# Two transformer blocks on 8 cores: the values of cross-attention groups multiplied two groups at a time instead of four

## Chip, cores and metric

The kernel runs on one Trainium2 chip, on all 8 cores. The batch of 32 sequences is divided: each core computes 4 sequences from input to output, and no core talks to another. The metric is the device time in microseconds of the slowest core.

## What is computed

The input is x (32 sequences x 100 tokens x 256), a conditioning vector per sequence, and a context of 361 tokens x 192 per sequence. Two transformer blocks run one after the other. Block 0 has 16 heads of 16 features, block 1 has 16 heads of 64 features with rotary positions. Each block is self-attention, cross-attention to the context, and an MLP. Everything is float32. Cut to what the change touches:

```python
sim  = einsum('bhid,bhjd->bhij', q, k) * HD ** -0.5   # 100 queries x 361 context tokens per head
attn = softmax(sim)
out  = einsum('bhij,bhjd->bhid', attn, v)             # the product with the values
x    = x + (out @ W_out + b_out)
```

## The kernel before

Every engine has its own program, written out by hand, and all of them walk the same list of **groups** (`Schedule.ORDER`). A group is one head of cross-attention or four heads of self-attention, for one sequence. There are 160: block 0 has 4 groups per sequence for self-attention and 16 for cross-attention, and block 1 the same. In order, groups 0 to 15 are self-attention of block 0 (sequences 0 to 3), 16 to 63 cross-attention of block 0 (sequences 0, 1, 2), 64 to 71 self-attention of block 1 (0, 1), 72 to 87 cross-attention of block 0 (3), 88 to 103 cross-attention of block 1 (0), 104 to 111 self-attention of block 1 (2, 3), and 112 to 159 cross-attention of block 1 (1, 2, 3).

PE goes over the groups two at a time. **Round n**, with n even, is this, in this order:

1. `scores` (line 1381): the products query by key of groups n and n+1, into two PSUM banks. They must wait until ScalarE has taken the exponentials of groups n-2 and n-1 out of these banks (`prob_ready`).
2. `transposes` (line 1413): the probabilities of groups n-2 and n-1 turned into PSUM (`turned`).
3. the dense steps that `TIMETABLE` gives for n and n+1: projections, weight products, MLP. A timetable found beforehand says at which n each stands, as `cv/1/3/2` at 149 (value projection of the context, block 1, sequence 3, tile 2) or `n2/1/3/0` at 156.
4. `values` (line 1449): the products probabilities by values of groups n-4 and n-3, into the one bank `features_out`.

In the trace round n begins with its burst of score matmuls (line 1409); round 16 begins at 79.33 us, round 158 at 457.53 us. ScalarE and VectorE do the same round in orders of their own: VectorE takes the maxima of the scores (line 1018), copies turned probabilities (line 1026) and then does its dense steps; ScalarE takes the exponentials (line 976), copies turned probabilities (line 986) and then does its dense steps. GpSimd does the rotary rotation (lines 766 and 767), among others.

`VALUE_GROUPS` (line 62) says how many groups' values are multiplied in one batch. For cross-attention it is 4, so `values` returns at once in every second round and does all four groups in the other. The lines that matter in `values`:

```python
batch = range(n + 1 - VALUE_GROUPS[kind], n + 1)
if (g + 1) % len(batch):
    return
...
if in_part == len(batch) - 1 and part:
    pe.wait_ge(dve_done, DVES[normalised(part - 1)])
for m in batch:
    e, count = plan.copied[m]
    pe.wait_ge(probT_ready[e], count)
...
    pe.wait_ge(act_done, ACTS["cv", L, s, 1 if L == 0 else p * NM + NM - 1])
for m in batch[::2]:
    for products in zip(value_products(m), value_products(m + 1)):
```

So the first batch of a part waits for two things besides the copied probabilities. A **part** is what one filling of `features_out` holds: a sequence's 16 heads in block 0, half of them (8 cross groups) in block 1. The bank must have been read by VectorE's normalisation of the part before it (steps `n1` and `n2`, line 1149), and ScalarE must have copied the projected values of this part out of PSUM (step `cv`, line 941).

Of the kernel before, what the change touches and what calls it, by code (L numbers as in the profile page):

```python
# [58 lines left out]
SWAP = [(p + 16) % 32 for p in range(32)]  # L59
SELF_HEADS = 4  # L60
HEADS_OF = {"self": SELF_HEADS, "cross": 1}
VALUE_GROUPS = {"self": 2, "cross": 4}
KEYS_OF = {"self": N, "cross": M}
PARTS = [1, 2]
STAGE_PARTS = 2
# [316 lines left out]
def two_blocks(nc, a, out):  # L382
    plan = Schedule()
    NG = len(plan.groups)
    with ExitStack() as ctx:
# [241 lines left out]
        with nc.Block() as block:  # L627
# [589 lines left out]
            def _(pe):  # L1217
# [231 lines left out]
                def values(n):  # L1449

                    L, kind, s, g = plan.groups[n]
                    batch = range(n + 1 - VALUE_GROUPS[kind], n + 1)
                    if (g + 1) % len(batch):
# [116 lines left out]
```

## Time and profile before

| | us |
|---|---|
| median of 3 runs | 489.01 (488.82 to 498.86) |
| the profiled execution | 488.2 |
| its span, slowest core (4) | 486.3 |
| spans of the other cores | 480.0 to 486.2 |

| engine | busy us | share of the span |
|---|---|---|
| PE (matmul) | 434.9 | 89% |
| PE weight load | 348.2 | 72% |
| VectorE (DVE) | 285.4 | 59% |
| ScalarE (ACT) | 286.7 | 59% |
| GpSimd (POOL) | 194.9 | 40% |

The profile is one execution, taken on the slowest core. The ends of matmuls are modelled, so this text times PE work from the start of one burst to the start of the next. "Idle before" in a row is the time that the engine stood idle ahead of the instruction, with the instruction that ended the wait. Of the span, 486.3 us, some 1.9 us are missing to the execution's own 488.2 us; they lie outside the first and last instruction.

### The profile page before, as it was taken

What the parts mean: (1) busy time and instruction counts of PE and PEld (TensorE: products, weight loads), DVE (VectorE), ACT (ScalarE), POOL (GpSimd) and SP (SyncE); (2) the same over time, 40 slices, a digit from 0 to 9 for tenths busy, and PEclk for the clock granted to TensorE, in tenths of its full rate; (3) what the DMA queues carried; (4) which work ended last, traced back from release to release, by engine and by line L of the source; (5) the groups of instructions that cost most, each with busy time, mean ns of one, the idle gap of its engine ahead of it and who ended that gap; (6) DMA issues with size and microseconds to landing.
All of it is one profiled execution on the core that took longest, in us unless ns stands there. A gap on an engine that the chain in (4) does not pass through costs nothing.

```text
span 486.3 us, 10298 instructions; the slowest of 8 cores (480.0 to 486.3 us)
## 1 busy us (share of the span) xinstructions
PE 434.9 (89%) x3536; PEld 348.2 (72%) x3536; DVE 285.4 (59%) x731; ACT 286.7 (59%) x938; POOL 194.9 (40%) x234
## 2 busy tenths in 40 slices
PE   0899899998799987997799969989998899999997
PEld 0788687666578875776678758677777677777786
DVE  2155443766342673674888257459879986757721
ACT  1156865776675536654666455676575668676722
POOL 4002013252520386232776316845525846445300
PEclk9989978999889998998999989999999999999999
DMA  7970001941200003010000051000001000000000
GB/s 199 299 224 3 10 2 50 328 151 49 68 22 0 2 1 118 1 32 1 1 2 1 1 181 32 1 2 1 1 3 31 1 1 2 1 1 1 2 18 18
DMA packets 11062, 22.65 MB, mean 47 GB/s; under 512 B 4016, under 2 KB 7328, under 8 KB 9604
## 3 DMA queue, kind: packets, MB, share of 16 engines
q1 hardware_dynamic: 11012, 22.00, 15.2%
q8 instruction: 30, 0.49, 0.4%
q14 instruction: 20, 0.16, 0.1%
HBM read 21.58 MB, written 0.41 MB: 45 GB/s over the span
## 4 chain that ended last, share of the span: by engine, by line
PE 60%; ACT 13%; DVE 11%; issue 7%; POOL 5%; DMA 3%; SPq 1%; ACTq 0%; DVEq 0%; POOLq 0%
PE dense L1220 36%; PE score L1409 9%; PE turned L1423 7%; ACT arena L976 6%; PE features_out L1472 6%; DVE arena L1018 3%; DVE arena L1091 2%; POOL arena L766 2%; POOL arena L767 2%; DMA arena<-in_wada 2%; ACT arena L826 1%; DVE arena L1093 1%; PE dense L1284 1%; SPq L631 1%; PE dense L1341 1%
## 5 line engine op out<-in xcount | busy, mean ns | idle before, releaser
L1220 PE MATMUL dense<-arena 128*128 128x200 f32 (+7 forms) x928 | 200.2, 367 | 17.5 <-DMA arena<-in_wada 13.5
L1220 PEld LDWEIGHTS dense<-arena 128*128 128x128 f32 (+3 forms) x928 | 155.0, 192 | 44.2 <-issue 21.8
L976 ACT ACTIVATE arena<-score,arena 100x361 f32<-100x361 f32 (+1 forms) x256 | 112.9, 459 | 53.4 <-DVE arena L1018 53.0
L1018 DVE TENSOR_REDUCE arena<-score 100x1 f32<-100x361 f32 (+1 forms) x160 | 78.7, 533 | 45.1 <-PE score L1409 44.6
L766 POOL TENSOR_TENSOR arena<-arena 128x361 f32<-128x361 f32 (+1 forms) x56 | 59.4, 1060 | 71.5 <-DVE arena L1093 69.3
L1423 PE MATMUL turned<-arena 100*128 100x100 f32 (+2 forms) x512 | 65.3, 267 | 0.0
L1423 PEld LDWEIGHTS turned<-arena 100*128 100x128 f32 (+2 forms) x512 | 50.8, 151 | 18.4 <-issue 17.1
L767 POOL TENSOR_TENSOR arena<-arena 128x361 f32<-128x361 f32 (+1 forms) x56 | 60.2, 1076 | 4.4
L1409 PE MATMUL score<-kc,q_split 64*100 64x362 f32 x384 | 48.2, 356 | 13.6 <-ACT arena L976 10.6
L754 POOL TENSOR_TENSOR arena<-arena 100x1 f32<-100x1 f32 (+1 forms) x28 | 17.7, 631 | 101.6 <-DVE arena L1049 101.2
L1472 PE MATMUL features_out<-arena 128*64 128x100 f32 (+5 forms) x1024 | 52.9, 258 | 0.9 <-DVE arena L1149 0.9
L976 ACT ACTIVATION_READ_ACCUMULATOR arena<-score,arena 100x1 f32 x256 | 53.6, 209 | 0.0
L1472 PEld LDWEIGHTS features_out<-arena 128*64 128x64 f32 (+5 forms) x1024 | 42.7, 125 | 12.6 <-issue 6.8
L1091 DVE TENSOR_TENSOR arena<-arena 128x361 f32<-128x361 f32 (+1 forms) x56 | 37.4, 668 | 24.3 <-ACT arena L826 20.8
L986 ACT COPY arena<-turned 128x300 f32<-128x300 f32 (+1 forms) x78 | 33.3, 427 | 27.4 <-PE turned L1423 27.3
L1409 PEld LDWEIGHTS score<-kc,q_split 64*100 64x100 f32 x384 | 27.3, 164 | 28.1 <-ACT arena L976 16.4
L1157 DVE TENSOR_TENSOR arena<-dense,arena 100x256 f32<-100x256 f32 x40 | 16.8, 420 | 41.7 <-PE dense L1220 41.5
L782 POOL COPY arena<-arena 100x512 f32<-100x512 f32 (+1 forms) x24 | 13.6, 566 | 64.1 <-DVE arena L1039 32.9
L826 ACT ACTIVATE arena<-dense 128x361 f32<-128x361 f32 (+1 forms) x56 | 27.1, 492 | 18.5 <-PE dense L1220 11.4
L1026 DVE COPY arena<-turned 128x300 f32<-128x300 f32 (+1 forms) x82 | 37.6, 476 | 0.7 <-PE turned L1423 0.7
L1220 PE MATMUL dense<-ctx_split,ck_split 128*128 128x362 f32 x160 | 34.1, 344 | 1.6 <-DVE ctx_split L1141 1.6
L1220 PE MATMUL dense<-cv_split,ctx_split 128*128 128x512 f32 (+1 forms) x120 | 33.5, 412 | 1.2 <-ACT arena L826 0.7
(69 smaller groups left out, 432.4 us busy)
## 6 DMA issues: line engine op xcount, KB each, us to landing
arena<-in_w_f SPq DMA_DIRECT2D x4, 1024.0 KB, 12.9
arena<-in_ctxT SPq DMA_DIRECT2D x4, 270.8 KB, 12.4
arena<-in_wada SPq DMA_DIRECT2D x1, 1024.0 KB, 11.0
arena<-in_wmod SPq DMA_DIRECT2D x1, 1024.0 KB, 12.5
arena<-in_w_q SPq DMA_DIRECT2D x1, 1024.0 KB, 7.6
arena<-in_w_k SPq DMA_DIRECT2D x1, 1024.0 KB, 10.2
arena<-in_w_v SPq DMA_DIRECT2D x1, 1024.0 KB, 13.9
arena<-in_w_o SPq DMA_DIRECT2D x1, 1024.0 KB, 16.9
```

What stands on the lines that cost most here:

```text
L766: then_wait(nc.gpsimd.tensor_tensor(runs, runs, repeat(cos[:, 0:n], shape), ALU.mult))
L767: nc.gpsimd.tensor_tensor(dst, dst, swapped[:, ri % ROPE_SLOTS, 0:reps * n], ALU.add).then_inc(pool_done, 1)
L826: return nc.scalar.activation(dst, dense_bank(step)[:, 0:reps * n], ACT.Copy, scale=SCALE[1] if kind in ("q", "q2") else 1.0)
L976: ins = nc.scalar.activation(prob[:, n % PROBS, k * keys:(k + 1) * keys], score[0:N, n % SCORE_BANKS, k * keys:(k + 1) * keys], ACT.Exp, b ...
L986: nc.scalar.copy(probT[0:p, n % TURNED_PROBS, 0:width], turned[0:p, n % TRANSPOSE_BANKS, 0:width])\
L1018: nc.vector.tensor_reduce(negmax[:, n % PROBS, 0:heads], score[0:N, n % SCORE_BANKS, 0:heads * keys].rearrange("p (h k) -> p h k", h=heads ...
L1026: nc.vector.tensor_copy(probT[0:p, n % TURNED_PROBS, 0:width], turned[0:p, n % TRANSPOSE_BANKS, 0:width])\
L1091: then_wait(nc.vector.tensor_tensor(sw.rearrange("p (r n) -> p r n", n=n), dst.rearrange("p (r n) -> p r n", n=n), repeat(sin[:, 0:n], [P, ...
L1220: mm = nc.tensor.matmul(out_, stationary, moving, start=(n == 0), stop=(n == len(pairs) - 1))
L1409: mm = nc.tensor.matmul(acc, query, key, start=start, stop=stop)
L1423: mm = nc.tensor.transpose(turned[0:mn, n % TRANSPOSE_BANKS, t * N:(t + 1) * N], prob[:, n % PROBS, m0:m0 + mn], ident[0:N, 0:N])
L1472: mm = nc.tensor.matmul(acc, vals, probs, start=start, stop=stop)
```

## The change

```diff
-VALUE_GROUPS = {"self": 2, "cross": 4}
+VALUE_GROUPS = {"self": 2, "cross": 2}
```

One number changes. `values` now goes to work in every round of a cross-attention stretch, on two groups. The matmuls are the same ones, in the same order among themselves: the same 12 instructions for each two groups. What moves is the first half of each batch, the values of groups n-6 and n-5, which before stood in round n and now stand at the end of round n-2, ahead of the scores of round n. There are 128 cross groups, so before there were 32 batches of four and now there are 64 batches of two. The self-attention groups keep their batches of two. The waits at the head of `values` move with the first batch of each part: `normalised(part - 1)` and `cv` are now waited for two groups earlier. The timetable of the dense steps, the buffers and all other engines' programs stay as they are.

## Rows read from the trace of the kernel before

**Rows 1.** The page: PE's busy time, and the chain that ended last by engine.

```profile
PE 434.9 (89%) x3536; PEld 348.2 (72%) x3536; DVE 285.4 (59%) x731; ACT 286.7 (59%) x938; POOL 194.9 (40%) x234
PE 60%; ACT 13%; DVE 11%; issue 7%; POOL 5%; DMA 3%; SPq 1%; ACTq 0%; DVEq 0%; POOLq 0%
```

**Rows 2.** PE's waits: line, releaser, us in total, times, longest.

```profile
PE score L1409 <- ACT arena L976: 12.1, 20, 1.5
```

**Rows 3.** PE's timeline: start, us, instructions. Batches of values and the scores behind.

```profile
345.36 0.91 PE L1472 MATMUL features_out<-arena 100*64 100x100 f32 x16
346.20 0.73 PE L1409 MATMUL score<-kc,q_split 64*100 64x362 f32 x6
...
400.85 1.26 PE L1472 MATMUL features_out<-arena 128*64 128x100 f32 x24
402.03 0.74 PE L1409 MATMUL score<-kc,q_split 64*100 64x362 f32 x6
```

**Rows 4.** PE's timeline: the scores that begin rounds 36, 38, 40, 42.

```profile
108.32 0.74 PE L1409 MATMUL score<-kc,q_split 64*100 64x362 f32 x6 [0.16 <-ACT arena L976]
...
111.91 0.73 PE L1409 MATMUL score<-kc,q_split 64*100 64x362 f32 x6
...
114.49 0.74 PE L1409 MATMUL score<-kc,q_split 64*100 64x362 f32 x6
...
117.24 0.73 PE L1409 MATMUL score<-kc,q_split 64*100 64x362 f32 x6 [1.33 <-ACT arena L976]
```

**Rows 5.** Stages: window, us, busy us (instructions) by engine, PE clock, DMA.

```profile
79.00:131.00 52.00, 46.44 (x482) 33.75 (x476) 31.48 (x77) 36.04 (x118) 19.45 (x24) 1.00 0.46 145
131.00:205.00 74.00, 67.95 (x526) 53.31 (x526) 34.87 (x90) 43.55 (x156) 30.77 (x33) 0.93 0.09 27
205.00:360.00 155.00, 141.98 (x1123) 113.91 (x1118) 104.95 (x272) 90.79 (x279) 76.28 (x81) 0.98 0.07 20
360.00:405.00 45.00, 40.63 (x334) 33.02 (x333) 39.26 (x100) 30.04 (x86) 28.57 (x30) 1.00 0.03 10
405.00:441.00 36.00, 33.02 (x261) 27.00 (x259) 24.27 (x56) 26.31 (x62) 17.99 (x20) 1.00 0.01 1
441.00:464.00 23.00, 22.55 (x222) 17.66 (x221) 14.79 (x38) 17.45 (x50) 7.28 (x9) 1.00 0.01 2
```

**Rows 6.** The same view of a shorter stage, in round 50.

```profile
131.40:136.40 5.00, 4.92 (x40) 3.93 (x40) 1.35 (x3) 2.57 (x9) 1.69 (x3) 0.50 0.39 105
```

**Rows 7.** PE's timeline: round 50, its scores, its values and the next scores.

```profile
131.48 1.23 PE L1409 MATMUL score<-kc,q_split 64*100 64x362 f32 x6 [1.33 <-ACT arena L976]
...
134.17 2.21 PE L1472 MATMUL features_out<-arena 128*32 128x100 f32 x24
136.32 1.23 PE L1409 MATMUL score<-kc,q_split 64*100 64x362 f32 x6
```

**Rows 8.** The chain that ended last, in time: first and last of 12 POOL pieces.

```profile
173.82 1.04 POOL arena L766
...
187.55 1.03 POOL arena L767
```

**Rows 9.** PE's timeline: scores of rounds 150, 156, 158, then the turning of round 160.

```profile
444.61 0.74 PE L1409 MATMUL score<-kc,q_split 64*100 64x362 f32 x6
...
454.66 0.74 PE L1409 MATMUL score<-kc,q_split 64*100 64x362 f32 x6
...
457.53 0.74 PE L1409 MATMUL score<-kc,q_split 64*100 64x362 f32 x6
...
460.06 0.75 PE L1423 MATMUL turned<-arena 100*128 100x100 f32 x6
```

**Rows 10.** ACT's timeline: steps cv/1/3/2 and cv/1/3/5.

```profile
444.71 0.59 ACT L941 COPY arena<-dense 105x512 f32<-105x512 f32 x1 [1.21 <-PE dense L1220]
...
457.76 0.61 ACT L941 COPY arena<-dense 105x512 f32<-105x512 f32 x1
```

**Rows 11.** DVE's timeline: step n2/1/3/0.

```profile
457.99 0.57 DVE L1149 TENSOR_TENSOR arena<-features_out,arena 128x400 f32<-128x400 f32 x1 [0.76 <-ACT arena L875]
```

## Prediction

> **What bounds the kernel now.** I read the page first: PE is busy 434.9 us, 89% of the span, and carries 60% of the chain that ended last, with ScalarE and VectorE at 13% and 11% of it [rows 1]. So PE is the bound in most places, but not in all, and a change that only moves PE work pays or costs according to the place. The stages show where: between 79 and 464 us PE stands idle in every stage, 5.6 us of the first 52, 3.0 of the 36 from 405, but only 0.45 of the last 23 [rows 5]. The list of waits names the cause: scores wait for exponentials 20 times, 12.1 us in all and at most 1.5 at once [rows 2].
>
> That wait is the loop that matters: scores of round n, maxima on VectorE, exponentials on ScalarE, scores of round n+2. The timeline shows its least period. Round 40 has neither dense steps nor values and still takes 117.24 - 114.49 = 2.75 us, of which PE waits 1.33. Round 38 has values and no dense step and takes 2.58. Round 36 has dense steps and no values and takes 3.59 without a wait at its end [rows 4]. So a round lasts 2.6 to 2.75 us at least. The reader should see the pattern: call the rounds without cross values *light* and those with four groups' values *heavy*. Dense steps were put into light rounds, and in the first stages many heavy rounds have none.
>
> **The move, and its price.** Nothing is removed. 32 light rounds get a batch of 12 matmuls and 32 heavy rounds lose 12 of their 24. A batch of 24 takes 402.03 - 400.85 = 1.18 us, a self-attention batch of 16 takes 346.20 - 345.36 = 0.84 [rows 3]. The slope is 0.34 / 8 = 0.043 us an instruction, and 1.18 - 24 x 0.043 = 0.16 is left over for each batch, however long. So two batches of 12 cost more than one of 24: a light round gets 12 x 0.043 + about 0.12 = 0.63 us (I take less than 0.16, as the passage from dense steps to scores that it replaces costs something too), and a heavy round loses 12 x 0.043 = 0.53, rounded up for its shorter drain. The bounds of the passage are 0 and 0.16; over the 21 light rounds below that pay at all, that is 2.5 us down and 0.8 up.
>
> **Light rounds, +9.9.** I went over all 32 in PE's timeline with the chain beside it.
> - Seven (28, 40, 48, 64, 84, 120, 128) end in a wait longer than 0.63, so the batch fills idle time, as in round 40 [rows 4]. Cost 0; if that cover were gone, 0.63 each.
> - Four more (44, 60, 136, 140) lie beside another chain that ends later: in 60 the rotation on GpSimd, 12 pieces one after the other from 173.82 to 188.58 [rows 8], in the others ScalarE's staging of weights or its dense steps. Cost 0.
> - Twelve (24, 32, 36, 56, 88, 100, 104, 116, 124, 132, 148, 156) end without a wait, on PE's side of the chain, like round 36 [rows 4]: 12 x 0.63 = 7.6.
> - Eight (20, 52, 76, 80, 92, 96, 144, 152) have a wait shorter than the batch close by, or slack on one side: about half, 8 x 0.28 = 2.2.
> - Round 160 is the tail; its two batches stand one behind the other, with one more passage: 0.1.
>
> **Heavy rounds, -7.4.** Nineteen save nothing, as they are at the loop's period (38 and 42 at 2.6) or have a wait behind them already, which grows. Twelve (22, 54, 58, 66, 78, 102, 118, 122, 126, 130, 134, 150) have dense steps and no wait: -6.4. In round 50 PE runs at the lower clock, 0.50 of full speed [rows 6]; its 24 matmuls take 2.15 us [rows 7], and half of that, -1.0, goes.
>
> **New waits, +1.9.** At the head of each part the waits come a round earlier. For most parts the released step is done long before. In two rounds it is not. In round 148 the new batch would start at 444.61, when the scores of round 150 start now [rows 9]; it needs cv/1/3/2, whose copy ends at 444.71 + 0.59 = 445.30 [rows 10]. With 0.1 to be released: 0.8 us. In round 156 it would start at 457.53 [rows 9], and needs cv/1/3/5, ending at 458.37 [rows 10], and n2/1/3/0, ending at 457.99 + 0.57 = 458.56 [rows 11]: 1.1 us. Behind the waiting matmul on PE stand the next scores, so VectorE's maxima and ScalarE's exponentials are late next. In the last stage PE has no idle time that would take this up [rows 5], and in round 158 the loop leaves none: scores at 457.53, turning of their round's predecessors at 460.06 [rows 9], 2.5 us, though the batch of values shrinks. So these two come out in full.
>
> **The sum.** 9.9 - 7.4 + 1.9 = +4.4 us. By stage: +1.7 (79 to 131), -1.8 (to 205), +2.0 (to 360), -0.9 (to 405), +0.3 (to 441), +3.1 (to the end). Against the profiled execution, 488.2, that gives 492.6; the median of the runs shown is 0.8 above it, so I forecast 493.5.
>
> **The clock.** Before round 50 PE waits 1.33 us ahead of its scores [rows 7], and then runs 5 us at 0.50 of full speed, 1.2 GHz [rows 6]. If rounds 46 to 50 were filled more evenly and the clock stayed up, the 5 us of work would take 2.5; 1.0 of that is already in the sum, so 1.5 more would come off, and the forecast would be 492.0. The Trainium skill (TensorE: Matmul & The Clock Gate, Part 1) says that the throttled state is the default and that sustained activity releases it; by that rule an even filling speaks for this gain. I leave it out of the sum: the waits of this place are for exponentials, whose period the change doesn't shorten.
>
> **The rivals.**
> - *Light rounds pay and heavy rounds don't* (the forecast reversed in its second term). For it: VectorE is busy 39.3 of the 45 us from 360 [rows 5], so in a heavy round the maxima or a rotation may be late as soon as PE is earlier. Against it: those rounds end without a wait of PE. All twelve lost: 493.5 + 6.4 = 500, slower by over 2%.
> - *The new waits spread.* Seven parts of block 1 now wait a round earlier. If each cost about the 1 us of the two that I found, 5 more: 498.5. Against it: in the other five the release comes well ahead of PE, or lies beside another chain, but a delayed ScalarE moves it.
> - *Evening out wins* (the other side). The loop gets room in the light rounds, so ScalarE and VectorE work off their dense steps there, and the next heavy rounds begin with less behind them. It decides if more than 4.4 of the light rounds' 9.9 us are covered; with all of it covered, 493.5 - 9.9 = 483.6; with half, 488.5. For it: the 20 waits for exponentials [rows 2]. Against it: the dense steps stand in the light rounds already, and the last stage is full.
> - *Nothing happens*, gains and losses cancel: 489. It needs the sum to miss by 4.4 without a mechanism of its own, or the heavy rounds to be worth more.
>
> **How the numbers follow.** Forecast 0.5, with its own range from 490 to 497 (the bounds of the passage, and half of the eight partly covered rounds either way). Heavy rounds give nothing, wholly or for the most part: 0.15. Waits spread: 0.1. Evening out: 0.15. Nothing: 0.1. The range that leaves out 2 in 10 reaches from 487 to 500.5. A measurement of this kernel tells 2%, 9.8 us, from no change: under 479.2 is faster, over 498.8 slower. Only the first two rivals reach that on the slow side, and not always: 0.19. The fast side needs more than all the light rounds' cost covered: 0.02.
>
> **What the profile would show.** Score-to-score periods of round 36 type up from 3.59 to 4.2, of round 40 type unchanged at 2.75 with PE's wait down from 1.33 to about 0.7, of heavy rounds without dense steps unchanged at 2.6. PE's waits for exponentials ahead of scores: more of them, behind the heavy rounds. 64 batches of 12, each some 0.63 us from start to next burst. New waits of values for ScalarE line 941 at round 148 and for VectorE line 1149 at round 156, 0.8 and 1.1 us. The stretch from the scores of round 148 to the end longer by 3 us. The forecast would be wrong if the light rounds' periods don't grow, or if the heavy ones with dense steps don't shrink.

## The result, and the profile after

| | us |
|---|---|
| before, median of 6 runs | 488.91 (486.71 to 498.86) |
| after, median of 6 runs | 506.61 (494.55 to 528.72) |
| ratio after / before | 1.0138, 95% interval 1.0096 to 1.0179 |

The kernel became slower by about 1.4%, so within 2%. The two medians can't be set against each other: in most runs of the kernel after, some cores ran a long stretch at a lower granted clock, and the ratio leaves such runs out. At 488.9 us it gives 495.7; the forecast of 493.5 was a ratio of 1.0092, just under the interval, and 495.7 lies inside the forecast's range of 490 to 497.

The page after describes core 2, one of those cores. Its busy time can't be compared with 434.9 us [rows 1] as it stands; the third row says why, with an 8 (a granted clock of 0.8 of full speed) in every slice from 88 to 202 us.

```profile
PE 458.4 (91%) x3536; PEld 362.3 (72%) x3536; DVE 284.6 (56%) x731; ACT 287.5 (57%) x938; POOL 195.1 (39%) x234
PE 70%; ACT 10%; DVE 8%; issue 5%; DMA 3%; POOL 2%; SPq 1%; DVEq 0%; ACTq 0%; POOLq 0%
PEclk9968866888888888998999989999999999999999
```

Two cores of the kernel after, span and mean granted clock:

```profile
core 2: 504.1 us, clock 0.917
core 4: 491.6 us, clock 0.972
```

Before, core 4 took 486.3 us at 0.965. All that follows, up to the experiments, compares core 4 with core 4: +5.3 us. PE's waits there (line waited for, total, times, longest) answer to [rows 2], 12.1 us in 20:

```profile
PE score L1409 <- ACT arena L976: 13.3, 22, 1.6
PE score L1409 <- POOL arena L767: 2.9, 2, 1.8
PE features_out L1472 <- DVE arena L1149: 2.1, 3, 1.0
PE dense L1220 <- ACT arena L826: 1.6, 2, 0.9
PE features_out L1472 <- ACT arena L941: 0.8, 1, 0.8
```

The stages, with windows cut where the same rounds start, answer to [rows 5]:

```profile
79.15:134.17 55.02, 48.97 (x482) 34.87 (x478) 31.45 (x77) 36.23 (x119) 20.58 (x25) 0.97 0.46 137
134.17:204.53 70.36, 64.34 (x518) 49.62 (x516) 34.58 (x90) 43.07 (x154) 29.70 (x32) 1.00 0.09 29
204.53:360.01 155.48, 141.56 (x1110) 112.62 (x1109) 102.84 (x269) 90.03 (x277) 75.64 (x81) 0.98 0.08 20
360.01:403.46 43.45, 39.33 (x321) 31.57 (x319) 38.15 (x95) 28.55 (x80) 26.27 (x27) 1.00 0.04 10
403.46:439.77 36.31, 33.52 (x263) 27.27 (x262) 23.24 (x56) 27.63 (x68) 17.95 (x20) 1.00 0.00 1
439.77:463.00 23.23, 20.06 (x171) 14.64 (x169) 15.54 (x39) 14.36 (x42) 9.90 (x11) 1.00 0.00 1
```

Against the same rounds before (52.15, 73.65, 153.84, 43.06, 36.02 and 19.48 us, from the starts of their scores) that is +2.9, -3.3, +1.6, +0.4, +0.3, +3.8. Forecast: +1.7, -1.8, +2.0, -0.9, +0.3, +3.1. The signs hold but for the fourth, and the first two are about twice as large.

Now the timeline of PE, the rounds of [rows 4] again, with their new batches:

```profile
109.05 0.74 PE L1409 MATMUL score<-kc,q_split 64*100 64x362 f32 x6 [0.53 <-ACT arena L976]
112.64 0.71 PE L1472 MATMUL features_out<-arena 128*32 128x100 f32 x12
113.28 0.74 PE L1409 MATMUL score<-kc,q_split 64*100 64x362 f32 x6
...
115.87 0.74 PE L1409 MATMUL score<-kc,q_split 64*100 64x362 f32 x6 [0.53 <-ACT arena L976]
117.22 0.71 PE L1472 MATMUL features_out<-arena 128*32 128x100 f32 x12
118.62 0.74 PE L1409 MATMUL score<-kc,q_split 64*100 64x362 f32 x6 [0.69 <-ACT arena L976]
```

Round 36 takes 113.28 - 109.05 = 4.23 us where it took 3.59. Round 38 takes 2.59 (before 2.58) and now ends in a wait of 0.53: its lighter batch saved nothing. Round 40 takes 2.75 as before, with its batch inside, and its wait fell from 1.33 to 0.69. Here all three kinds of round did what was forecast.

And the two new waits, ACT and PE, then DVE and PE:

```profile
446.93 0.59 ACT L941 COPY arena<-dense 105x512 f32<-105x512 f32 x1 [1.18 <-PE dense L1220]
447.66 0.74 PE L1472 MATMUL features_out<-arena 128*64 128x100 f32 x12 [0.77 <-ACT arena L941]
...
461.70 0.57 DVE L1149 TENSOR_TENSOR arena<-features_out,arena 128x400 f32<-128x400 f32 x1 [0.77 <-ACT arena L875]
462.33 0.74 PE L1472 MATMUL features_out<-arena 128*64 128x100 f32 x12 [1.04 <-DVE arena L1149]
463.00 0.74 PE L1409 MATMUL score<-kc,q_split 64*100 64x362 f32 x6
```

0.77 and 1.04 us, forecast 0.8 and 1.1.

### The profile page after: what moved, and what is told of

Same layout as the page of the kernel before. It is cut to its first block, busy times and chain, and to the rows that moved or that the text cites. A ratio compares the mean times of both kernels' runs of the same rounds, so it can differ in the third digit from the quotient of the medians.

```text
span 504.1 us, 10298 instructions; the slowest of 8 cores (487.3 to 504.1 us)
## 1 busy us (share of the span) xinstructions
PE 458.4 (91%) x3536; PEld 362.3 (72%) x3536; DVE 284.6 (56%) x731; ACT 287.5 (57%) x938; POOL 195.1 (39%) x234
## 4 chain that ended last, share of the span: by engine, by line
PE 70%; ACT 10%; DVE 8%; issue 5%; DMA 3%; POOL 2%; SPq 1%; DVEq 0%; ACTq 0%; POOLq 0%
PE dense L1220 43%; PE score L1409 10%; PE turned L1423 8%; PE features_out L1472 7%; ACT arena L976 4%; DVE arena L1018 2%; DVE arena L1091 2%; DMA arena<-in_w_cv 2%; DMA arena<-in_wada 1%; PE dense L1284 1%; ACT arena L826 1%; SPq L631 1%; DVE arena L1093 1%; PE dense L1341 1%; DVE arena L1149 1%
## 5 line engine op out<-in xcount | busy, mean ns | idle before, releaser
L1220 PE MATMUL dense<-arena 128*128 128x200 f32 (+7 forms) x928 | 212.3, 383 | 16.8 <-DMA arena<-in_wada 12.8
L1220 PEld LDWEIGHTS dense<-arena 128*128 128x128 f32 (+3 forms) x928 | 163.8, 203 | 45.5 <-issue 21.2
L1423 PE MATMUL turned<-arena 100*128 100x100 f32 (+2 forms) x512 | 67.7, 274 | 0.2 <-DVE arena L1026 0.2
L1423 PEld LDWEIGHTS turned<-arena 100*128 100x128 f32 (+2 forms) x512 | 52.9, 155 | 19.3 <-issue 17.5
L1472 PE MATMUL features_out<-arena 128*64 128x100 f32 (+5 forms) x1024 | 61.8, 269 | 2.9 <-DVE arena L1149 2.1
L1472 PEld LDWEIGHTS features_out<-arena 128*64 128x64 f32 (+5 forms) x1024 | 44.0, 129 | 24.8 <-issue 13.2
L1409 PE MATMUL score<-kc,q_split 64*100 64x362 f32 x384 | 50.1, 368 | 11.0 <-ACT arena L976 7.6
L1409 PEld LDWEIGHTS score<-kc,q_split 64*100 64x100 f32 x384 | 28.5, 173 | 22.3 <-ACT arena L976 11.9
## 6 DMA issues: line engine op xcount, KB each, us to landing
arena<-in_w_f SPq DMA_DIRECT2D x4, 1024.0 KB, 12.1
```

The lines of the kernel that those rows point to most:

```text
L1220: mm = nc.tensor.matmul(out_, stationary, moving, start=(n == 0), stop=(n == len(pairs) - 1))
L1409: mm = nc.tensor.matmul(acc, query, key, start=start, stop=stop)
L1423: mm = nc.tensor.transpose(turned[0:mn, n % TRANSPOSE_BANKS, t * N:(t + 1) * N], prob[:, n % PROBS, m0:m0 + mn], ident[0:N, 0:N])
L1472: mm = nc.tensor.matmul(acc, vals, probs, start=start, stop=stop)
```

## The ledger of rounds

A difference of 5 us can hide larger ones. I took each round's period (start of its scores to start of the next scores) in both traces of core 4 and subtracted, from round 16 to the scores of round 158:

| class of the forecast | forecast | measured |
|---|---|---|
| 12 light rounds at full price, with the 2 new waits | +7.6 +1.9 | +10.7 |
| 8 light rounds partly covered | +2.2 | +5.8 |
| 4 light rounds beside another chain | 0 | +3.3 |
| 7 light rounds covered by idle time | 0 | +1.3 |
| 12 heavy rounds that pay | -6.4 | -9.7 |
| heavy round 50 | -1.0 | -2.2 |
| the other heavy rounds | 0 | -3.5 |
| rounds that don't change | 0 | 0.0 |
| sum | +4.3 | +5.7 |

(The start of round 16 and the tail give back 0.3, hence 5.3 in the span.) So the light rounds cost 21.1 where 11.7 was forecast, and the heavy ones gave 15.5 where 7.4 was. The net hides two errors of opposite sign. Part of both is clock: rounds 48, 50, 66, 78, 96 and 98, where one of the two traces has a stretch at 0.50, add up to -4.0. At like clock the same six give about -0.9; that is an estimate from the other traces, as round 78 lies at full clock in no trace of the kernel before. With that the schedule alone costs 5.5 + 3.1 = 8.6 us on this core (5.5 is the sum less 0.2 at the start), and the clock gave back about 3.

For the experiments I use one ruler on PE's timeline: from the scores of round 100 to those of round 158, where cores run at full clock. Over all 16 cores of two profiled executions of the kernel before it is 165.37 to 165.79, mean 165.59; over all 24 cores of three of the kernel after, 171.12 to 171.44, mean 171.26. Most of the spread stands in rounds 144 and 146; the other rounds of the ruler repeat to 0.05 us from core to core. So the ruler tells some 0.4 us on one core, and single rounds tell less than a tenth, which no total time allows.

## The experiments

**The same kernel again, on another chip**, and the parts of block 0 or block 1 alone. All edits of this kind change one line of the kernel before, where C is a condition:

```diff
-                    batch = range(n + 1 - VALUE_GROUPS[kind], n + 1)
+                    batch = range(n + 1 - (2 if kind == "self" or C else 4), n + 1)
```

> The changed kernel once more, unchanged, for a tighter interval and a page of its own. In the trace after the change, on core 4, light rounds (those that gained a batch) last 0.61 to 0.70 us longer, heavy rounds with dense steps 0.51 to 0.53 us shorter, and rounds 148 and 156 grew by 2.00 and 1.76 us. Theory (periods of rounds): 494 to 496, ratio 1.010 to 1.016, and the same differences again. Rival (the difference is one of the clock only, which differs from execution to execution): the rounds that differ are others this time.

Ratio 1.0148 [1.0092, 1.0204]. The ruler gives 171.20 to 171.44 on the eight cores, and the rounds that differ are the same ones. The result repeats.

C is `L == 0`:

> Batches of two in block 0's cross-attention only (light rounds 20 to 64 and 76 to 88), fours in block 1. Theory: the round differences after the change, summed over rounds 20 to 90 and leaving out the rounds in which the granted clock differs, give +2.3 us; the clock stays up a little longer there and gives back up to 3.8. So 487.5 to 491, no more than 0.5% from before. Rival (the cost lies in all batches alike, half of the whole in each block): +3.3, 492.

C is `L == 1`:

> Batches of two in block 1's cross-attention only (light rounds 92 to 104 and 116 to 160), fours in block 0. Theory: the round differences from 92 on sum to +7.0 us, 3.0 of them from the new waits in rounds 132, 140, 148 and 156: 495 to 496.5, at least as slow as the whole change. Rival (half in each block): 492.

Block 0: ratio 0.9981 [0.9910, 1.0052]. Block 1: 1.0130 [1.0034, 1.0227]. Scores of rounds 100 and 158, block 0 alone on its core 2:

```profile
291.11 0.71 PE L1409 MATMUL score<-kc,q_split 64*100 64x362 f32 x5 [0.67 <-issue]
...
456.85 0.57 PE L1409 MATMUL score<-kc,q_split 64*100 64x362 f32 x4
```

and block 1 alone on its core 2:

```profile
303.27 0.57 PE L1409 MATMUL score<-kc,q_split 64*100 64x362 f32 x4 [1.19 <-issue]
...
474.41 0.57 PE L1409 MATMUL score<-kc,q_split 64*100 64x362 f32 x4
```

165.74 and 171.14 us: the ruler of before and of after (165.73 and 171.19 in the mean of all cores). So the halves don't act on each other there, and all of the loss that the times can show is block 1's.

**The four rounds whose values come up against a new wait go back to fours.** C is `n // 4 * 4 not in (128, 136, 144, 152)`; a number Q stands for the pair of rounds Q+4 (light) and Q+6 (heavy).

> Batches of two everywhere but in the first four groups of the parts whose light rounds are 132, 140, 148 and 156, where the batch of four stays; these four are where values waited for another engine after the change (0.42, 0.25, 1.64, 1.04 us within the round). Theory: the new waits (3.0 us beyond the 0.4 that was there before) and four passages of 0.12 go, so 3 to 3.5 us less than the full change: 491.5 to 492.5. Rival (the waits only show slack that is lost elsewhere): within 1 us of the full change, 494.5 or more.

The ratio, 1.0138 [1.0048, 1.0228], can't tell it from the full change. The ruler can, on core 1 (scores of round 150, then of 156 and 158):

```profile
447.66 0.74 PE L1409 MATMUL score<-kc,q_split 64*100 64x362 f32 x6
...
458.23 0.75 PE L1409 MATMUL score<-kc,q_split 64*100 64x362 f32 x6 [0.51 <-ACT arena L976]
461.10 0.74 PE L1409 MATMUL score<-kc,q_split 64*100 64x362 f32 x6
```

Round 156 is back at 2.87, as before; the ruler gives 168.49 here and 168.37 in the mean of all cores, 2.9 us less than the full change. That is just under the 3 to 3.5 expected, as the heavy rounds 134, 142 and 150 no longer save. Half of the loss of block 1 hangs on four pairs.

**The awaited steps earlier,** with everything in twos, and the same timetable under the old batches:

```diff
- 146: cv/1/3/1 ck/1/3/4 ks/1/3/3 ck/1/3/5
+ 146: cv/1/3/1 cv/1/3/2 ck/1/3/4 ks/1/3/3 ck/1/3/5
...
- 149: r2/1/3/0 nm/1/2/2 cv/1/3/2 qs/1/3/3 ks/1/3/6
+ 149: r2/1/3/0 nm/1/2/2 qs/1/3/3 ks/1/3/6
...
+ 154: cv/1/3/5 n2/1/3/0!
...
- 156: n2/1/3/0 cv/1/3/5
```

> Batches of two everywhere, and in the timetable cv/1/3/2 moved from 149 to 146, cv/1/3/5 and n2/1/3/0 from 156 to 154 (n2 on VectorE in its own round), so that the first batches of rounds 148 and 156 find their values copied and their bank read. Theory: the waits of values, 0.77 us at round 148 and 1.04 at 156, go; rounds 146 to 158 are together about 1.8 us shorter than with the full change; what was added by light rounds stays. Rival (the waits only show slack lost elsewhere): rounds 146 to 158 together within 0.5 us of the full change.

> The control of the run before: batches of four as before, and only the three timetable steps moved. Theory: nothing waits for these steps in the kernel before, so rounds 146 to 158 are together within 0.5 us of the kernel before, ratio 0.995 to 1.005. Rival (the earlier steps are faster by themselves): 1 us or more shorter here too.

Values without a wait, in twos, core 3:

```profile
444.08 0.74 PE L1472 MATMUL features_out<-arena 128*64 128x100 f32 x12
444.75 0.74 PE L1409 MATMUL score<-kc,q_split 64*100 64x362 f32 x6
...
459.75 0.74 PE L1472 MATMUL features_out<-arena 128*64 128x100 f32 x12
```

From the scores of round 146 to those of 158: before 27.11, after 30.25, twos with the steps earlier 27.71, fours with them 28.02. Both waits are gone, and 2.5 of the 3.1 us with them, more than the 1.8 expected. With fours the same timetable costs 0.9 where at most 0.5 was expected; at the end of round 156 a wait stands where the moved steps were, ahead of the scores of round 158, on core 0:

```profile
452.66 0.74 PE L1409 MATMUL score<-kc,q_split 64*100 64x362 f32 x6 [1.25 <-ACT arena L976]
```

So the new waits were mended, not moved, and the steps earlier are no gain of their own. But twos, mended, still take 0.6 more than before. The medians were 504.41 us for twos with the steps earlier and 500.07 for fours with them, beside 500.40 for the kernel before; no ratio could be formed, and the table below has the cores.

**Rounds with dense steps and no wait.** Five of them I had costed at full price, and round 152 at 0.28. C is `n // 4 * 4 in (20, 28, 32, 84, 100, 148)`.

> Batches of two only for six quads of groups, those of the light rounds 24, 32, 36, 88, 104 and 152: each has dense steps and no wait at its end, and the heavy round behind each has none and is at the loop's period. Theory (a batch costs its time where PE is the bound and gives nothing back where the loop is): the sum of the differences seen there, 0.67 + 0.49 + 0.65 + 0.67 + 0.69 + 0.52 = +3.7 us, ratio 1.0075. Rival (evening out gives the other engines room, the cost comes from the passages alone): 6 passages of 0.12, +0.7.

Core 6, round 88 and round 152 (scores, batch, scores):

```profile
253.66 0.73 PE L1409 MATMUL score<-kc,q_split 64*100 64x362 f32 x6 [0.68 <-ACT arena L976]
260.69 0.71 PE L1472 MATMUL features_out<-arena 128*32 128x100 f32 x12
261.33 0.74 PE L1409 MATMUL score<-kc,q_split 64*100 64x362 f32 x6
...
461.02 0.74 PE L1409 MATMUL score<-kc,q_split 64*100 64x362 f32 x6
...
464.23 0.73 PE L1409 MATMUL score<-kc,q_split 64*100 64x362 f32 x6
```

Round 88 takes 7.67 (before 7.03), round 152 3.21 (before 2.59). The three pairs of 88, 104 and 152 cost 0.65, 0.67 and 0.52: 1.84, expected 1.88; the other three lie in a stretch at 0.81 on all cores of this trace. The median was 503.06 us, beside 500.40 for the kernel before. Over the cores of its runs with a mean clock above 0.955 (table below) this kernel takes 4.4 ± 0.9 us more than before, expected 3.7. The room in the light rounds came back nowhere. "Evening out wins" falls.

**Only rounds that end in a long wait.** C is `n // 4 * 4 in (24, 36, 44, 80)`.

> Batches of two only for the four quads of groups whose light rounds 28, 40, 48 and 84 end in a wait longer than a batch (0.83 to 1.48 us). Theory on periods: these rounds and the heavy ones behind them keep their 2.6 to 2.75 us (84: 3.8), so 0.0 us from the schedule, only PE's waits shrink by 0.64. Theory on the clock (the idle time ahead of rounds 42 and 50 is what lets the clock fall): on cores that are otherwise at full clock, rounds 42 to 52 lie wholly at 1.00 where the kernel before has a stretch at 0.50, 1 to 2 us less there. Rival (the clock's stretches fall where they do whatever the waits are): as many cores with a stretch at 0.50 in rounds 42 to 52 as in the kernel before.

Ratio 0.9984 [0.9933, 1.0036]. In the profiled execution all eight cores were at 0.81 from round 16 to 64, so I set it beside cores of the kernel before that were at 0.81 too. Rounds 28, 40, 48 and 84 keep their periods to 0.02, and the waits at their ends are 0.65 to 0.74 shorter: cover is real cover. Of the heavy rounds behind them, 30 and 42 took 2.67 for 2.89 at this clock.

The theory on the clock held as well, at this level, as no core was at full clock here. The scores that begin round 50 and the window of this round (us, busy us by engine, PE clock, DMA), in the kernel before (core 6 of its repeat on the same chip):

```profile
136.62 0.81 PE L1409 MATMUL score<-kc,q_split 64*100 64x362 f32 x6 [1.28 <-ACT arena L976]
136.62:141.00 4.38, 4.38 (x38) 3.51 (x38) 1.35 (x3) 1.97 (x7) 1.45 (x3) 0.57 0.46 120
```

and with the four batches in the waits, core 4:

```profile
136.73 0.82 PE L1409 MATMUL score<-kc,q_split 64*100 64x362 f32 x6 [0.54 <-ACT arena L976]
136.73:139.57 2.84, 2.67 (x26) 1.91 (x26) 1.35 (x3) 1.67 (x7) 1.48 (x3) 0.81 0.67 183
```

In rounds 42 to 52 the clock of no core fell. Over all traces: where the batches of rounds 40 and 48 are not in their waits, 55 of 56 cores have a stretch at 0.50 in these rounds; where they are, 6 of 56. The rounds 42 to 52 took 21.2 us here (20.4 to 22.1), and 22.4 (22.1 to 23.3) on the 34 cores at 0.81 of kernels without these batches.

**The best of both:** twos only where a pair costs nothing, or where its heavy round had paid more than its light one. C is `n // 4 * 4 in (16, 52, 60, 72, 116, 124)`, once beside the kernels above and once more on another chip; behind it, the kernels before and after once more.

> Batches of two only for the six quads whose light rounds are 20, 56, 64, 76, 120 and 128: the light round has a wait at its end or within it that covers the batch, or the heavy round behind is bound by PE. Theory: -0.25 - 0.4 - 0.5 - 0.1 - 0.5 - 0.45 = -2.2 us by the round differences, ratio 0.9955, near what can be measured; in the trace the six pairs of rounds are together 2 us shorter. Rival (every batch costs its passage wherever it stands): +0.7.

> The six quads of e8 once more, for the time against the kernel before. On cores whose mean granted clock was over 0.955, e8 had a mean span of 481.6 us (28 cores) and the kernel before 484.2 (126 cores). Theory: that difference again, -2 to -3 us on such cores, ratio 0.993 to 0.997. Rival (every batch costs its passage, the difference is the clock's accident): +0.7 us on the mean of such cores, ratio 1.00 or above.

> The kernel before, unchanged, on this chip: which cores have a stretch at 0.50 in rounds 42 to 52, and the periods of all rounds, to set beside the run before it. Theory: periods equal to those of the profile before to 0.03 us except where the clock differs. Rival: they vary by tenths of a microsecond, and the differences read from single traces mean less.

> The changed kernel on the same chip. Theory: less time at 0.50 than in the kernel before (33 against 28 us, as the mean over undisturbed cores in the first two profiles), and the same periods of rounds 92 to 158, 237 to 238 us together against 231. Rival: the time at 0.50 is the same in both, and the first profiles differed by accident.

Of the first run of the best of both, two cores:

```profile
core 2: 496.8 us, clock 0.913
core 5: 477.9 us, clock 0.979
```

Medians of the two sets: 499.35 (before, beside it, 500.40) and 497.72 (498.25), and no ratio could be formed. On the time of the slowest core the version is not shown to be faster: in every run at least two cores had the stretch at 0.81 told of below. The ruler gives 165.42, and 165.37 in the mean of 16 cores, 0.2 less than before; from round 120 to 134 the pairs of 120 and 128 gave 0.30 of the 0.95 hoped for. Their savings met waits that the kernel before does not have there or has shorter (none, and 0.15), and that the full change has too (0.22 and 0.42); the start of round 128, and a dense step of round 132:

```profile
376.52 0.75 PE L1409 MATMUL score<-kc,q_split 64*100 64x362 f32 x6 [0.29 <-issue]
...
390.84 1.94 PE L1220 MATMUL dense<-arena 128*100 128x256 f32 x8 [0.41 <-DVE arena L1149]
```

The repeats of the kernels before and after: 498.15 and 505.32 us, and on the ruler 165.76 and 171.28. At full clock the periods of the kernel before repeat to 0.05 us but for rounds 46, 50, 52, 88, 144 and 146 (and round 40 on one core), so its theory held for most rounds, nearly to its 0.03, and its rival for these. From round 92 to the scores of round 158 the kernel before takes 204.9 and the kernel after 210.8 us on cores 1 and 0 of these repeats; the 231 and 237 of the expectation don't belong to these rounds, but their difference, 6 us, is the one measured.

**All cores together.** Every run gives eight spans and mean clocks. Taken over all runs, cores with a mean clock above 0.955, called undisturbed here (time at 0.50 is worked out as 2 x (1 - clock) x span; standard errors beside the means, as if the cores of one run were independent):

| kernel | cores | span, us | against before | us at 0.50 |
|---|---|---|---|---|
| before | 164 | 484.3 ± 0.2 | | 32.6 |
| after | 52 | 491.6 ± 0.3 | +7.3 | 27.4 |
| block 0 alone | 44 | 484.9 ± 0.3 | +0.6 | 24.6 |
| block 1 alone | 8 | 490.7 ± 0.6 | +6.4 | 32.8 |
| without the new waits | 8 | 488.8 ± 0.5 | +4.5 | 28.1 |
| twos, steps earlier | 18 | 487.9 ± 0.5 | +3.6 | 24.2 |
| fours, steps earlier | 12 | 484.3 ± 0.9 | 0.0 | 30.4 |
| rounds with dense steps only | 10 | 488.7 ± 0.9 | +4.4 | 32.2 |
| idle-covered rounds only | 22 | 484.4 ± 0.5 | +0.1 | 27.4 |
| best of both | 50 | 481.6 ± 0.3 | -2.7 | 27.8 |

So on undisturbed cores the selective version beats both kernels, by 2.7 and 10 us, and the steps earlier halve the loss of the full change. Against the kernel before on the same chip it is 2.7 us on one chip (481.5 ± 0.4 against 484.2 ± 0.3) and 2.1 on the other (481.6 ± 0.4 against 483.7 ± 0.4). That is the size of the theory's -2.2, but not all of it comes by the theory's way: in rounds at full clock I find -0.8 (rounds 20 and 22 -0.25, 56 to 60 -0.16, 64 and 66 -0.11, 120 to 134 -0.30; 76 and 78 can't be read), and the rest, some 1.9, goes with 4.8 us less at 0.50. That split is an estimate.

## Why the prediction held, and where it was wrong

**Right.** The price of a batch: fourteen light rounds take 0.61 to 0.69 more (0.63 forecast), eight heavy ones 0.51 to 0.53 less (0.53). One more passage costs 0.64 - 0.52 = 0.12 us. The loop's period, 2.6 to 2.75, and that rounds at it save nothing (38, 42, 90). The idle cover (28, 40, 64, 84 at 0.00 to 0.02; round 48 too, where both traces are at full clock). The two new waits, 0.77 and 1.04 us for 0.8 and 1.1. The last stage, from round 148 on, was forecast at +3.1 and took +3.75: it is +3.14 only if the 0.61 saved in round 146 is counted with it.

**Wrong: "Four more (44, 60, 136, 140) lie beside another chain that ends later ... Cost 0".** They cost 0.64, 1.01, 0.69 and 0.97, and only with the rounds behind them does it come out small. Rounds 140 and 142 together took 0.10 more, 136 and 138 0.35. Rounds 60 and 62 took 1.01 more and 0.64 less. The 0.37 left is not the price of this batch: with round 60 in fours and 56 and 58 in twos (the best of both) round 60 still takes 0.36 more and round 62 saves nothing, so 60 gives back a part of the 1.16 that 58 had saved, and its own batch came back whole in 62. That fits the rotation on GpSimd deciding the end of this stage. Round 46 varies by 2 us from core to core, so rounds 44 and 46 can't be read on these cores; at 0.81 in both kernels they take 0.74 more and 0.62 less. So "another chain ends later" held for the pair of 60, nearly for those of 44 and 140, and missed by 0.35 for that of 136. What was wrong in all four is that the light round keeps its length: it grows by the whole batch, and the heavy round behind it gives all or part of it back. The "other heavy rounds" in the ledger, -3.5, are mostly this: 62, 82, 94, 138, 142 and 146 saved 3.6 where I had nothing. I judged single rounds where pairs had to be judged.

**Wrong: round 120 among the idle-covered.** It cost 0.52, by a path that the wait does not show. VectorE, before and then after:

```profile
359.56 0.54 DVE L1141 TENSOR_TENSOR ctx_split<-arena,ctx_split 128x361 fp32r<-128x361 f32 x1 [0.21 <-ACT ctx_split L955]
360.01 0.97 DVE L1018 TENSOR_REDUCE arena<-score 100x1 f32<-100x361 f32 x2
```

```profile
361.12 0.54 DVE L1141 TENSOR_TENSOR ctx_split<-arena,ctx_split 128x361 fp32r<-128x361 f32 x1 [0.24 <-ACT ctx_split L955]
361.57 0.97 DVE L1018 TENSOR_REDUCE arena<-score 100x1 f32<-100x361 f32 x2
```

The scores of round 120 start at 358.97 and 360.01, so their maximum comes 1.04 us behind them before and 1.56 after. It stands behind the split of the context, whose releaser on ScalarE did not come earlier when PE saved 0.47 in round 118. What 118 saved, 120 gave back. The best of both shows it by itself: there 118 keeps its four groups, 120 has its new batch, and 120 takes 2.85 us as before. So the batch of 120 is covered, as forecast, and what failed is the -0.53 booked for 118.

**Mis-sized: "about half, 8 x 0.28".** The eight partly covered rounds took 5.8, 1.39 of it round 96 with a clock stretch. Five of the others took 0.6 or more (52, 76, 80, 92, 152): within the round, slack that is a little shorter than the batch was worth next to nothing. Behind 80 and 92 the heavy rounds paid it back (82 -0.62, 94 -0.53); behind 152 nothing did (-0.09).

**Missed: three more waits.** The rival "the new waits spread" had a small part: in round 132 a dense step waits 0.27 longer, in round 140 the values 0.25. Not the 1 us each that it was priced at. In round 148 a dense step waits 0.87 for ScalarE's line 826 where it waited 0.38: round 146 had saved 0.61, and ScalarE's step did not come earlier with it. So round 148 took 2.00 more where 0.63 + 0.8 was forecast.

**Wrong: "I leave it out of the sum".** The clock came. The reason given for leaving it out, that the change doesn't shorten the period of the exponentials, is true and beside the point: round 40 keeps its 2.75 us, but PE waits 0.69 in it instead of 1.33. In rounds 42 to 52 the granted clock fell to 1.2 GHz (0.50) on 55 of 56 cores with the long waits and on 6 of 56 with the filled ones, and on none of the 8 where only the four idle-covered batches were moved. The Trainium skill's rule (TensorE: Matmul & The Clock Gate, Part 1), that activity releases the throttle, agrees with these counts and with the column of time at 0.50: 32.6 us before, 27.4 after.

A single pair of traces can mislead here. The scores of round 66, before and after, on core 4:

```profile
188.71 1.46 PE L1409 MATMUL score<-arena 64*100 64x100 f32 x16 [2.46 <-POOL arena L767]
```

```profile
189.84 0.95 PE L1409 MATMUL score<-arena 64*100 64x100 f32 x16 [1.82 <-POOL arena L767]
```

The batch of round 64 filled 0.64 us of the wait; before, the granted clock of round 66 is 0.73 and it takes 6.37 us, after, 1.00 and 4.63. But on undisturbed cores the clock fell in this round in 12 of 18 traces with the long wait and in 13 of 24 with the short one, so this fill is not shown to keep the clock up. At full clock in both the round takes 4.76 and 4.64: the half-batch that left it was worth 0.12 there, not the 0.53 booked.

Within each kernel a microsecond at 0.50 less goes with 0.40 us less of span, so 5.2 us less would be worth about 2.1; this is an estimate. It is not confirmed by the kernel with the four idle-covered rounds alone: it also has 27.4 us at 0.50, and its span on undisturbed cores did not fall (484.4 ± 0.5; 484.7 ± 0.4 for the kernel before on the same chip). On cores at 0.81 it took 494.7 ± 0.3 against 495.5 ± 0.2, 0.8 less, near the 1.2 that rounds 42 to 52 gave. Where the rest goes stays open.

So the time fell into the range partly by luck, with two errors that partly cancelled: a schedule that cost 8.6 us on core 4 where 4.4 was forecast, above all because the light rounds cost more than booked and the heavy ones behind them gave only a part of it back, against a clock gain of 2 to 3 us left out. "Heavy rounds don't pay" falls as well: they paid more than forecast, 4.0 against 3.2 us from round 102 to 142, stretches without clock changes.

## What to carry to other kernels

Splitting a batch costs one passage (0.12 us here) where both halves meet an engine that is the bound, the whole half-batch (0.64) where only the round that gains it is bound by PE, and nothing where that round waits anyway; so choose the places from a ledger of periods, not one setting for all. Follow a delay to where it meets another chain, and count pairs of rounds: a single round does not tell what a batch costs, as the next may give it back. Before a consumer is moved earlier, list what it waits for and when that ends; two waits of 0.8 and 1.0 us, foreseen to 0.1, were more than half of the last stage's loss, and moving the three steps that they waited for took them away. A trace of one core shows one accident of the clock; count the falls over all cores before a change is credited with them.

## What was unexpected of the hardware

On the chips of these runs many cores had a third level of granted clock. Core 2 of the kernel after, the windows 90 to 130 and 130 to 200 us:

```profile
90.00:130.00 40.00, 37.34 (x332) 26.84 (x328) 24.04 (x60) 25.05 (x81) 11.21 (x15) 0.81 0.52 152
130.00:200.00 70.00, 68.92 (x445) 53.92 (x446) 30.40 (x74) 37.77 (x118) 29.91 (x30) 0.81 0.06 16
```

On this core the granted clock was 0.81 from about 45 us to 203 us, with some 0.50 around 70 us; the cores of the kernel before that had it (mean clock 0.90 to 0.94) were slower by 11.3 us (495.6 ± 0.1 over 209 cores, against 484.3). The cores 2 and 3 of a die had it while core 1 did not (487.3 us at 0.979). It goes by pairs: in all runs but one, of the cores 0 and 1, 2 and 3, 4 and 5, 6 and 7, either both had a mean clock under 0.94 or neither. Of the 246 dies of these runs all four cores were under it in 100, two in 98 and none in 47, though all cores run the same kernel. The Trainium skill (TensorE: Matmul & The Clock Gate, Part 1) tells of a peak-current limiter that takes a whole die to 13/16 once three of its cores run dense matmuls. The level agrees, 13/16 is 0.81; that the whole die goes does not agree with cores 0 and 1 here. As the time is that of the slowest core, this stretch hid the gain of the selective version: its disturbed cores took 494.6 ± 0.2, only 1.0 less than those of before, where the undisturbed ones took 2.7 less.
